# Self-attention of a decoder layer: score operands with the batch as the innermost index, scores one slot ahead, later loads spread

**Profile.** The page is one execution under the profiler, slowest core; times in us unless marked ns, Lnnn a source line. Parts: engine busy times, 40 slices in busy tenths (PEclk is TensorE's granted clock), DMA queues, the critical chain, the costliest instruction groups (busy, mean ns, idle before and its releaser), DMA issues. The chain is left out here.

```text
span 803.9 us, 24509 instructions
## 1 busy us (share of the span) xinstructions
PE 635.8 (79%) x8579; PEld 553.6 (69%) x8579; DVE 533.4 (66%) x1613; ACT 429.5 (53%) x958; POOL 258.3 (32%) x354
## 2 busy tenths in 40 slices
PE   2187877767749999999999999999751499999930
PEld 1165555545438888888988888888650499999930
DVE  3256656765455777888888889887754367777715
ACT  2155545544326666666666666666420377777720
POOL 2212221221021112333333333332234056767640
PEclk9999999999759999999999999999995699999975
DMA  8656456655124000000000000000004222222109
GB/s 261 171 132 147 106 140 151 150 147 130 31 79 198 9 9 16 19 20 20 20 21 20 20 20 20 14 14 12 12 22 86 48 73 75 74 73 70 52 8 313
DMA packets 81482, 60.36 MB, mean 75 GB/s; under 512 B 47552, under 2 KB 73793, under 8 KB 81168
## 3 DMA queue, kind: packets, MB, share of 16 engines
q1 hardware_dynamic: 70752, 48.10, 22.8%
q0 software_dynamic: 4544, 8.47, 3.4%
q10 hardware_dynamic: 6128, 3.02, 1.4%
HBM read 37.06 MB, written 23.41 MB: 75 GB/s over the span
## 5 line engine op out<-in xcount | busy, mean ns | idle before, releaser
L1168 POOL DMA_INDIRECT results_by_token<-ex_y,ex_dest x78 | 79.1, 1014 | 27.3 <-issue 25.2
L403 DVE TENSOR_REDUCE sa_z<-sa_ps_s 128x8 f32<-128x512 f32 x64 | 44.3, 691 | 62.4 <-PE sa_ps_s L494 60.3
L1279 PE MATMUL ex_o<-ex_w_now,ex_hT 128*128 128x128 f32 x624 | 75.7, 275 | 0.0
L1279 PEld LDWEIGHTS ex_o<-ex_w_now,ex_hT 128*128 128x128 f32 x624 | 72.8, 192 | 0.0
L827 DVE TENSOR_REDUCE ca_neg_max<-ca_st 128x8 f32<-128x512 f32 x64 | 43.3, 676 | 43.8 <-PE ca_st L1043 25.6
L712 POOL DMA_INDIRECT rows_by_expert<-ro_rows,ro_place_u x64 | 63.3, 989 | 22.4 <-issue 21.7
L1081 PE MATMUL ca_m<-ca_wo,ca_oT 128*128 128x128 f32 x512 | 63.8, 279 | 2.1 <-DVE ro_logits L915 2.1
L1192 ACT ACTIVATE ex_hT<-ex_h,ex_b_now 128x256 f32<-128x256 f32 x156 | 61.4, 473 | 4.0 <-PE ex_h L1268 3.5
L1268 PE MATMUL ex_h<-ex_xT_hi,ex_w_now 128*128 128x256 f32 x312 | 62.1, 297 | 1.3 <-DVE ex_xT_lo L1240 1.3
L756 ACT COPY ca_q<-ca_p 128x512 f32<-128x512 f32 x64 | 37.6, 588 | 47.6 <-PE ca_p L982 47.5
L1081 PEld LDWEIGHTS ca_m<-ca_wo,ca_oT 128*128 128x128 f32 x512 | 61.1, 195 | 2.4 <-issue 2.4
(11 more groups left out here) (198 smaller groups left out, 1812.8 us busy)
## 6 DMA issues: line engine op xcount, KB each, us to landing
sa_q_scratch<-sa_q_parts SPq DMA_DIRECT2D x64, 96.0 KB
sa_q_st<-sa_q_scratch SPq DMA_DIRECT2D x16, 384.0 KB, 3.8
sa_k_st<-sa_k_scratch SPq DMA_DIRECT2D x16, 384.0 KB, 4.6
ex_rows<-rows_by_expert SPq DMA_DIRECT2D x39, 130.0 KB, 2.3
w<-in_ff_w SPq DMA_DIRECT2D x2, 2048.0 KB, 10.1
co_both<-results_by_token SPq DMA_DIRECT2D x8, 512.0 KB, 7.8
ca_keys<-in_ctxT SPq DMA_DIRECT2D x16, 128.0 KB, 2.2
out_x<-x_sb ACTq DMA_DIRECT2D x8, 256.0 KB, 6.5
```

The source lines that it names most:

```text
L403: nc.vector.tensor_reduce(z[:, b % 2, :, MAX_ROW:MAX_ROW + G1], ps_s[b % 2][:, :].rearrange("p (a g k) -> p a g k", a=2, g=G1), axis=AX.X, ...
L1168: nc.gpsimd.indirect_dma_start(result_dram, at, y[:, q, h, :], None, bounds_check=TOPK * BATCH * SEQ - 1, oob_is_err=False)\
L1279: ins = nc.tensor.matmul(ps_o[q][:, h * P:(h + 1) * P], hT[:, q, c, h * P:(h + 1) * P], w2_now[:, (slot - 1) % SLOTS, c, :], start=(c == 0 ...
```

**Old kernel.**

| | us |
|---|---|
| time, median of 3 runs | 804.07 (802.36 to 806.75) |
| profiled execution: its time / span of the core | 805.75 / 803.9 |
| first score matmul (L494) starts | 38.2 |
| last score matmul starts | 210.6 |
| cross-attention's first load is issued (L675) | 229.33 |
| PE busy over the span | 635.8 (79%) |
| DVE busy over the span | 533.4 (66%) |

**Task.**

```python
q = (x @ Wq).reshape(b, s, 16, 8).transpose(0, 2, 1, 3)
k = (x @ Wk).reshape(b, s, 4, 8).transpose(0, 2, 1, 3)   # v alike; k and v repeated for 4 heads each
attn = jnp.einsum('bhqd,bhkd->bhqk', q, k) * scale
attn = attn + slopes[None, :, None, None] * rel[None, None, :, :]
attn = jax.nn.softmax(attn, axis=-1)
out = jnp.einsum('bhqk,bhkd->bhqd', attn, v)
x = x + out.transpose(0, 2, 1, 3).reshape(b, s, 128) @ Wo
```

**Modification.**

`q_st` and `k_st` get the batch of the step as their innermost index, so that the operands of a batch's score matmuls are read with a step of four elements (16 bytes). `q_parts` and `k_parts` are written in the order token, batch by ScalarE and VectorE, and go to the scratch in five transfers per step (one for q, four for k) where there were eight. The write of zeros to the scratch of k moves ahead of the load of most of x, and the fifteen loads for later stages are issued five at a time in steps 0 to 2. TensorE issues the scores of batch n+1 in slot n, after the turned maxima of n-1. The transposed scores get two banks, the product with the values one bank instead of two; its two halves are issued in slots 1 and 2, and the division, the move of `att` and the product with Wo come correspondingly later. The projections of a step are issued at the end of slot 3 of the step before, and TensorE starts on three loads, not nine. The rest of the diff moves waits and repeats such index changes.

```diff
+    q_st = f32r("sa_q_st", 2, HG, SEQ, STEP)
+    k_st = f32r("sa_k_st", 2, G1, SEQ, STEP)
     v_bd = f32("sa_v_bd", 2, STEP, 96)
     z = f32("sa_z", 2, 2, P)
...
+    ps_z, ps_pv = pb("ps_z"), pb("ps_pv")
+    ps_st = [pb("ps_st0"), pb("ps_st1")]
 
     s_wload = sem("sa_weights_loaded")
...
-    q_dram = nc.dram_tensor("sa_q_scratch", (2, 32, 3, STEP, HG, SEQ), FP32).ap()
-    k_dram = nc.dram_tensor("sa_k_scratch", (2, 32, 3, STEP, G1, SEQ), FP32).ap()
-    WRITES, PLACES = 8, 2
+    q_dram = nc.dram_tensor("sa_q_scratch", (2, HG, 32, 3, TOK), FP32).ap()
+    k_dram = nc.dram_tensor("sa_k_scratch", (2, 32, 3, G1, TOK), FP32).ap()
+    WRITES, PLACES = 5, 2
...
-    LOADS, LATER = 7, 15
+    LOADS, LATER = 6, 15
+
+    split = lambda t: t[:, :].rearrange("p (b h q) -> p b h q", b=STEP, h=HG)
+
+    by_token = lambda t, par: t[:, par, :, :].rearrange("p a (q b) -> p a b q", b=STEP)
+    of_batch = lambda m, rows: ps_proj[0:rows, TOK * m:TOK * m + TOK].rearrange("p (b q) -> p b q", b=STEP)
...
-            for dst, src in ((wq_raw[:, :], w["sa_wq"]), (wk_raw[:, :], w["sa_wk"])):
+            for dst, src in ((wq_raw[:, :], w["sa_wq"]), (wk_raw[:, :], w["sa_wk"]), (ident[:, :], w["ident"])):
                 sp.dma_start(dst, src).then_inc(s_qk, 16)
-            for dst, src in ((ident[:, :], w["ident"]), (z[:, :, :, :], w["sa_z"]),
-                             (q_rows[MAX_ROW:P, :], w["sa_q_rows"][MAX_ROW:P, :]),
-                             (k_rows[MAX_ROW:P, :], w["sa_k_rows"][MAX_ROW:P, :]), (wv[:, :], w["sa_wv"]),
-                             (ones_gd[:, :, :], w["sa_ones"]), (wo[:, :], w["sa_wo"])):
+            for dst, src in ((q_rows[MAX_ROW:P, :], w["sa_q_rows"][MAX_ROW:P, :]),
+                             (k_rows[MAX_ROW:P, :], w["sa_k_rows"][MAX_ROW:P, :]), (z[:, :, :, :], w["sa_z"]),
+                             (wv[:, :], w["sa_wv"]), (ones_gd[:, :, :], w["sa_ones"]), (wo[:, :], w["sa_wo"])):
                 sp.dma_start(dst, src).then_inc(s_wload, 16)
+            sp.wait_ge(s_zero, 4)
+            sp.dma_start(k_dram.rearrange("x r a g t -> (r a) x (g t)"), zeros[0:MAX_ROW, :].unsqueeze(1).broadcast_to([MAX_ROW, 2, G1 * TOK]))\
+              .then_inc(s_kzero, 16)
             rest = slice(TPS * X_PARTS[-1], TILES)
             sp.dma_start(x_sb[:, rest, :], x_dram[:, rest, :]).then_inc(x_loaded[-1], 16)
...
             sp.wait_ge(s_kzero, 16)
+            of_later = ((wqT[:, :, :], w["ca_wqT"]), (wkT[:, :, :], w["ca_wkT"]), (wv_raw[:, :], w["ca_wv"]),
...
             def body(s, par):
 
@@ -215,32 +216,34 @@
 
                     wait(sp, s_ST, STEP * s)
                     wait(sp, s_written[1 - par], written(s + 1, 1 - par))
-                    for st, dram in ((q_st, q_dram), (k_st, k_dram)):
-                        sp.dma_start(st[0:MAX_ROW, 1 - par, :, :, :].rearrange("r b h q -> r (b h q)").bitcast(FP32),
-                                     dram[1 - par, :, :, :, :, :].rearrange("r a b h q -> (r a) (b h q)"))\
-                          .then_inc(s_placed[1 - par], 16)
+                    sp.dma_start(q_st[0:MAX_ROW, 1 - par, :, :, :].rearrange("r h q b -> r h (q b)").bitcast(FP32),
+                                 q_dram[1 - par, :, :, :, :].rearrange("h r a t -> (r a) h t")).then_inc(s_placed[1 - par], 16)
+                    sp.dma_start(k_st[0:MAX_ROW, 1 - par, :, :, :].rearrange("r g k b -> r (g k b)").bitcast(FP32),
+                                 k_dram[1 - par, :, :, :, :].rearrange("r a g t -> (r a) (g t)")).then_inc(s_placed[1 - par], 16)
+                if live(s - 2, STEPS):
+                    wait(sp, s_att, s - 1)
+
+                    for b in range(STEP):
+                        sp.dma_start(by_batch[par][:, :, b, :], att[32 * b:32 * b + 32, par, :, :])\
+                          .then_inc(s_out[par], 16)
                 if live(s + 2, STEPS):
 
                     wait(sp, s_lo, 2 * (s + 3))
                     if live(s, STEPS):
                         wait(sp, s_placed[par], placed(s, par))
-                    for n, (parts, dram, size) in enumerate(((q_parts, q_dram, 32), (k_parts, k_dram, HD1))):
-                        for h in range(HG):
-                            rows = slice(size * h, size * h + size)
-                            to = dram[par, :, :, :, h, :].rearrange("r a b t -> r (a b) t")
-                            sp.dma_start(to[rows, :, :] if n else to,
-                                         parts[rows, par, :, :].rearrange("r a (b t) -> r (a b) t", b=STEP).bitcast(FP32))\
-                              .then_inc(s_written[par], 16)
-                if live(s - 1, STEPS):
-                    wait(sp, s_att, s)
-
-                    for b in range(STEP):
-                        sp.dma_start(by_batch[1 - par][:, :, b, :], att[32 * b:32 * b + 32, 1 - par, :, :])\
-                          .then_inc(s_out[1 - par], 16)
-                    wait(sp, s_out[1 - par], STEP * moved(s - 1, 1 - par))
-                    sp.dma_start(attT[:, 1 - par, :], by_head[1 - par]).then_inc(s_move[1 - par], 16)
-
-            pipeline(sp, -2, STEPS + 1, body)
+                    sp.dma_start(q_dram[par, :, :, :, :].rearrange("h r a t -> (h r) (a t)"),
+                                 q_parts[:, par, :, :].rearrange("p a t -> p (a t)").bitcast(FP32)).then_inc(s_written[par], 16)
+                    for g in range(G1):
+                        rows = slice(HD1 * g, HD1 * g + HD1)
+                        sp.dma_start(k_dram[par, rows, :, g, :], k_parts[rows, par, :, :].bitcast(FP32)).then_inc(s_written[par], 16)
+                if live(s - 2, STEPS):
+                    wait(sp, s_out[par], STEP * moved(s - 2, par))
+                    sp.dma_start(attT[:, par, :], by_head[par]).then_inc(s_move[par], 16)
+                if isinstance(s, int) and 0 <= s < 3:
+                    for dst, src in of_later[5 * s:5 * s + 5]:
+                        sp.dma_start(dst, src).then_inc(s_later, 16)
...
                     wait(act, s_written[par], written(s, par))
-                nc.scalar.copy(q_parts[:, par, 0:2, :], ps_proj[:, 0:TOK].unsqueeze(1).broadcast_to([P, 2, TOK])).then_inc(s_hi, 1)
-                nc.scalar.copy(k_parts[0:32, par, 0:3:2, :], ps_proj[0:32, TOK:2 * TOK].unsqueeze(1).broadcast_to([32, 2, TOK]))\
+                nc.scalar.copy(by_token(q_parts, par)[:, 0:2, :, :], of_batch(0, P).unsqueeze(1).broadcast_to([P, 2, STEP, SEQ])).then_inc(s_hi, 1)
+                nc.scalar.copy(by_token(k_parts, par)[0:32, 0:3:2, :, :], of_batch(1, 32).unsqueeze(1).broadcast_to([32, 2, STEP, SEQ]))\
                   .then_inc(s_hi, 1)
...
 
                     buf = par if b else 1 - par
                     wait(act, s_Z, n)
-                    nc.scalar.copy(q_st[MAX_ROW:P, buf, (b - 1) % STEP, :, :].rearrange("p h q -> p (h q)"),
-                                   ps_z[MAX_ROW:P, 0:256]).then_inc(s_rows, 1)
-                if b == 1 and live(s + 2, STEPS):
+                    nc.scalar.copy(q_st[MAX_ROW:P, buf, :, :, (b - 1) % STEP], ps_z[MAX_ROW:P, 0:256].rearrange("p (h q) -> p h q", h=HG))\
+                      .then_inc(s_rows, 1)
+                if b == 0 and live(s + 2, STEPS):
                     high_parts(s, par)
-                if b == 1 and live(s + 1, STEPS):
+                if b == 2 and live(s + 1, STEPS):
...
-                        nc.vector.tensor_tensor(parts[0:rows, par, 2 - m, :], ps_proj[0:rows, TOK * m:TOK * m + TOK],
-                                                parts[0:rows, par, 0, :].bitcast(FP32), ALU.subtract).then_inc(s_lo, 1)
+                        to = by_token(parts, par)
+                        nc.vector.tensor_tensor(to[0:rows, 2 - m, :, :], of_batch(m, rows),
+                                                to[0:rows, 0, :, :].bitcast(FP32), ALU.subtract).then_inc(s_lo, 1)
...
+                if b == 1 and live(s - 2, STEPS):
+                    wait(dve, s_rec, 2 * (s - 1))
+                    nc.vector.tensor_tensor(att[:, par, :, :].rearrange("p h q -> p (h q)"), ps_pv[:, 0:256],
+                                            recip[:, :], ALU.mult).then_inc(s_att, 1)
+                if b == 1:
+                    residual()
...
+                maxima()
+                if b == 0:
+                    reciprocals(1, s - 2)
...
+                if b == 2 and live(s + 2, STEPS):
+                    low_parts()
+                if b == 3:
+                    reciprocals(0, s - 1)
...
-            pe.wait_ge(s_wload, 16 * LOADS)
+            pe.wait_ge(s_qk, 48)
...
-                if isinstance(s, int) and s == 0 and b == 0:
+                if isinstance(s, int) and s == -1 and b == 1:
+                    pe.wait_ge(s_wload, 16 * LOADS)
+                if isinstance(s, int) and s == -1 and b == 3:
 
                     pe.wait_ge(s_prep, 2)
                     pe.wait_ge(s_rest, 2)
...
-                if live(n, BATCH):
-
```

(120 more changed lines are left out.)

71 lines of the change are left out of this document (18 added, 53 removed).

**Effect.** Slower: a run takes 6.3% more time than it did.

The kernel became slower: 856.25 us (median of 4 runs, 845.01 to 857.09) against 803.22 us for the kernel before (4 runs, 798.11 to 806.75); ratio 1.0633, 95% interval 1.0527 to 1.0739. The forecast was 771 us.

A forecast was written before the change was run, and what follows sets the result against it. The prediction took self-attention to be bound by SyncE's list of transfers. From 804 us it took 24 for shorter steps and 12 for earlier first scores, and added 3 for the later loads: 771 us, range 757 to 789.

The forecast's parts named there:

- the later stages are untouched: Stages after self-attention, cross-attention included: the change was taken to leave them as they were, adding nothing to the sum.
- SyncE's list binds, the change relieves it: Self-attention's steady step: SyncE's transfers set the 10.39 us period; three fewer part writes free 2.1 us.
- First scores at about 26 us, 12 us less: Start of self-attention: with the zeros written early, first scores come at about 26 us in place of 38.2.
- I estimate 9.3 us per step: Self-attention's 16 steps: each falls from 10.8 to 9.3 us, above TensorE's 8.2 us floor, saving 24 us.
- strongest way to slower: Self-attention: 16-byte step lengthens each score matmul with load by 0.3 us; 13 us per step; kernel 825 us; any slowdown 0.07.
- The drain is as long as before: End of self-attention, behind the last scores: its length was taken as unchanged, adding nothing to the sum.
- The later loads give back about 3 us: Self-attention's steps 0 to 2: loads for later stages compete with the placements and cost about 3 us.

**Why the prediction was wrong.**

**The later stages were taken as untouched. This is the main cause of the outcome.** The forecast said "the later stages are untouched" and put them at nothing. The change leaves TensorE's program six instructions shorter ahead of cross-attention's loop. That loop, in which no instruction was changed, then stops twice each time it branches back to its head, four times in all, for about 3.3 and 2.6 us, while TensorE waits for no semaphore and all engines come to stand still. The branch itself takes 4.7 to 5.0 us instead of 0.21. In the kernel after these stops sum to 24.2 us. Behind the first stop of each turn the granted clock falls to half (the 1.2 GHz level of 1.2 and 2.4) for about seven microseconds, and cross-attention takes 430.8 us instead of 399.9. With six instructions added ahead of the loop, as waits that are met at once, the changed kernel took 822.6 us instead of 856.3 and cross-attention 399.3 us. With six instructions fewer, the kernel before took 835.9 us instead of 801.7 and cross-attention 430.6 us. The instruction queue moved 71 blocks in the two kernels with the stops and 35 in the two without. So 33.6 of the 53 us by the medians, 31.5 by the stage, are the place of a loop in the program. The other 20 us are for the most part self-attention's, which ends 16.4 us later, and with them alone the kernel is still slower than before (ratio 1.019, interval 1.011 to 1.028) and not 33 us faster. The profile page of before could not show it as a cost: the trap lies six instructions away from the kernel before.

The Trainium skill, in "Runtime: NRT & Kernel Launch", section "Instruction fetch mechanics", says that programs are loaded in blocks of 16 KiB, 256 instructions, that straight code mostly hides this and that a taken branch to a block outside the two that are held stalls for its load. The traces agree in kind: 0.57 MB in 35 packets is 16 KB each, and the stops stand at the backward branch. They do not agree on two: in the kernels without the stops the branch goes back over 1592 instructions, more than six blocks, in 0.21 us. The same section gives TensorE room for 2048 instructions, eight such blocks; by that figure a loop of 1592 would stay resident wherever it begins. The measurement decides against that reading, since the same loop was loaded anew in two kernels and not in two others. An estimate from the section's block and from the traces fits all four: in the kernels with the stops the second one comes six instructions behind the loop's head, so a block seems to end there and the loop lies in eight blocks (6 + 1586 instructions); six instructions later it begins with a block and lies in seven (1592 / 256 = 6.2). Seven were kept over the branch and eight were not. Only these two places were run, so neither the number of blocks held nor which other places are good is shown.

**"SyncE's list binds, the change relieves it."** The relief held: the four q writes took 2.84 us and the single one takes 0.34, and SyncE now stands idle for 2.5 and 4.7 us within a step. That the list set the old pace fits its trace, but no run relieves it and changes nothing else; the relief did not shorten the step in any version that was run.

**"First scores at about 26 us, 12 us less."** Held: 27.7 us, 10.5 us less.

**"I estimate 9.3 us per step."** This step failed too. It came out at 12.6 us (198.3 us for 63 slots, times 4; 10.9 us before by the same count), and 12.5 us with the loop's place put right. Two terms were left out or mis-sized, one made by the 16-byte step of the operands, the other by that step and the new order together:

- TensorE's reads. The forecast had no price and put them into its rounding. By the medians a score matmul went from 284 to 422 ns and its weight load from 189 to 332 ns. At full clock two score matmuls with their loads hold TensorE for 0.66 instead of 0.40 us in the old order, and for 0.81 instead of 0.48 us in the new one. With eight such pairs per step I estimate 2.1 to 2.6 us. At the half clock a pair in the new order takes 0.80 us with the 16-byte step and 0.78 us without it, so nearly all of the price falls at full clock. In the changed kernel with operands read element after element, self-attention ended 15.6 us sooner, at 230.1 us. The forecast named this as its strongest way to slower, at a chance of 0.07 for all of slower, with 0.3 us per matmul and load where 0.13 to 0.17 was measured. The 825 us that it gave for that case lie near the 822.6 us of the kernel with the loop's place put right; that is in part luck, since the price was about double the measured one and other losses stood in for the rest.
- ScalarE's copies. The forecast did not see that they write with the same step. They went from 0.59 and 0.57 to 1.10 and 1.13 us (the parts) and from 0.36 to 0.61 us (the rows of maxima). The new order also put the part copies in front of the exp that the value products wait for. TensorE idled 0.77 us there, its granted clock was then at the half level for about six microseconds, and a half of the value products took 1.93 us, against 1.05 at full clock. With the copies one slot later self-attention ended 10.3 us sooner and the clock between 40 and 200 us was 0.91 instead of 0.81. That wait is not all that moves the clock: with plain operands and the copies left where they are it was 0.89.

The two runs (plain operands, copies one slot later) can overlap in what they remove, and their sum of 26 us must not be read as an account; what both together would give was not run. The layout by itself, in the old order, took 815.8 us, with self-attention 6.9 us longer: even with SyncE relieved, the reads cost more than the transfers saved. The new order by itself took 833.7 us; TensorE then waits 45.6 us for the divided result, whose read back stands behind eight part writes, and that this placement is the cause was argued and not tested. So the idea of the forecast, to trade SyncE's transfers for strided operands, lost in every version that was run.

The Trainium skill, "Advanced Engine Details and Errata", section "Memory Cachelines", says that SBUF is read in lines of 16 bytes and that an access pattern with a new line per element pays. Every fourth float32 is that case, and the traces agree on TensorE (284 to 422 ns), ScalarE (0.36 to 0.61 us) and VectorE (0.42 to 0.62 us for the low part of q). The page gives no factor; here it was 1.5 to 2.0, on TensorE nearly all of it at full clock.

**"The drain is as long as before."** A small miss: 21.5 us for 18.7, probably since the work behind the last score is spread over one more step.

**"The later loads give back about 3 us."** Not isolated by any run.

**What to carry to other kernels.**

When a stage that nobody edited gets slower, compare the length of the branch that closes its loop (4.7 us against 0.21 here), the "issue" waits at the loop's head and the packets of the instruction queue before looking for another cause; a few met waits ahead of the loop show in one run whether its place in the program is at fault, and every comparison of versions of a kernel with long loops should hold that place fixed. A layout that saves transfers must be priced at every reader and writer, TensorE's weight load and ScalarE's copies included. Look what an engine does in front of the densest work of another: two copies moved behind the exp were worth 10 us here.

**What the runs showed of the hardware that was not expected.**

- The place of a loop in TensorE's program decided over 31 us in a stage of 400, by six instructions; the backward branch took 4.7 to 5.1 us instead of 0.21 to 0.24, and the two stops of a turn were 3.2 to 3.7 us and 2.4 to 2.9 us.
- Matmuls and weight loads of the scores took about as long with the 16-byte step at the full clock (a pair 0.81 us) as at the half clock (0.80 us); with plain operands it was 0.48 and 0.78 us.
- The granted clock fell in the new order without the layout too (0.82 between 40 and 200 us, TensorE busy 107 of 160 us), and little with the layout in the old order (0.91, busy 140 us; 0.95 in the kernel before). So the strided reads alone do not make it fall. In the new order it rose from 0.81 to 0.91 with ScalarE's copies one slot later and to 0.89 with plain operands. Which of TensorE's waits it goes with is not settled.
- VectorE's subtraction and scaling of the normalised rows (`sa_xn`) became much longer on average with nothing changed in it: 13 of its 32 instructions took over 2 us, where one did before, and most of the others about 0.34 us as before. The groups of the kernel before:

```profile
L428 DVE TENSOR_SCALAR sa_xn<-x_sb,sa_mean_var,sa_rstd 128x128 f32<-128x128 f32 x16 | 7.3, 495 | 0.0
...
L428 DVE TENSOR_SCALAR sa_xn<-x_sb,sa_mean_var,sa_rstd 128x128 f32 x16 | 4.8, 339 | 0.0
```

and of the kernel after:

```profile
L453 DVE TENSOR_SCALAR sa_xn<-x_sb,sa_mean_var,sa_rstd 128x128 f32 x16 | 18.6, 1202 | 3.9 <-POOL sa_rstd L271 3.9
...
L453 DVE TENSOR_SCALAR sa_xn<-x_sb,sa_mean_var,sa_rstd 128x128 f32<-128x128 f32 x16 | 15.2, 989 | 5.5 <-POOL sa_rstd L271 5.5
```

In the new order it can fall beside GpSimd's 1.89 us reset of the rows of maxima: 11 of those 13 overlap it, and the one of the kernel before does not. In the kernel with ScalarE's copies one slot later, for instance, the timeline has the two side by side:

```profile
142.16 2.33 DVE L453 TENSOR_SCALAR sa_xn<-x_sb,sa_mean_var,sa_rstd 128x128 f32 x2 [0.24 <-POOL sa_rstd L271]
142.26 1.89 POOL L282 TENSOR_TENSOR sa_q_st<-sa_zeros 4x1024 fp32r<-4x1024 f32 x1
```

That adds 21.7 us of VectorE's time over the stage. The Trainium skill, "SBUF — State Buffer", section "SBUF: two separate sides", tells of a port pair shared by VectorE and GpSimd, held for a whole instruction; these rows agree with it in kind; no run moves the reset away. Whether it lengthened the stage was not tried.
